# Other numbers in the table of TensorE's filler matmuls

## The chip, the cores and the metric

The kernel runs as one program on all eight cores of one Trainium2 chip. The cores form two dies, cores 0 to 3 and cores 4 to 7. Every core works on its own batches and none waits for another, but the eight spans differ, and the time that counts is that of the slowest core, in microseconds (us) on the device. TensorE's clock is granted at one of two levels, 2.4 GHz (shown as 1.00 in the profile) and 1.2 GHz (shown as 0.50).

## The reference

Two blocks in a row on 64 sequences of 64 tokens with 256 channels; `ctx` is a second input of the same shape.

```python
def L0(ctx, x, mask):                       # cross attention and an MLP
    h = concat([ctx, x], axis=1)            # 128 keys
    q = x @ q_w + q_b; k, v = split(h @ kv_w + kv_b)
    attn = softmax(where(mask, q @ k.T / 16, -inf)) @ v        # 16 heads of 16
    out = rmsnorm(attn @ out_w + out_b + x) * postnorm_w
    return gelu(out @ mlp_w1 + mlp_b1) @ mlp_w2 + mlp_b2 + x

def L1(x, state):                           # RWKV block, 32 heads of 8
    xa = layernorm(x); sx = shifted(xa) - xa
    xk, xw, xv, xr, xg = xa + sx * (maa_stack + tanh((xa + sx * maa_x) @ maa_w1) @ maa_w2)
    w = exp(-exp(time_decay + tanh(xw @ td_w1) @ td_w2))
    r, k, v, g = xr @ Wr.T, xk @ Wk.T, xv @ Wv.T, silu(xg @ Wg.T)
    for t in range(64):                     # per head, s is 8x8
        a = k[t] outer v[t]; out[t] = r[t] @ (u * a + s); s = a + w[t] * s
    x1 = x + (groupnorm(out) * g) @ Wo.T
    xc = layernorm(x1); sx2 = shifted(xc) - xc
    rr = sigmoid((xc + sx2 * ffn_maa_r) @ Wfr.T); kk = relu((xc + sx2 * ffn_maa_k) @ Wfk.T) ** 2
    return x1 + rr * (kk @ Wfv.T)
```

## The kernel before, in words

Each core has eight sequences, in two groups (0 and 1) of four; a group is 256 columns (tokens), its 256 channels lie as two halves on 128 partitions. All data is float32 but for the mask and a block of ones.

The work is cut into named pieces, and five written-out orders (`PE_ORDER`, `ACT_ORDER`, `DVE_ORDER`, `POOL_ORDER`, `SP_ORDER`) say in which order each engine takes them, the two groups interleaved. `0:v1` is piece v1 of group 0. Engines wait for each other by semaphores alone. The eight banks of PSUM, where TensorE writes, are dealt out by the table `BANKS`; `opened(g, name)` makes TensorE wait until the last user of that bank has freed it.

Pieces that matter here:

- At the start group 0's `q`, `k0`, `k1`, `v1`, `v0` project the inputs (lines 441, 466, 473), each behind the load of its weights; `sc0`, `sc1` are the attention scores (lines 507, 511), on which the softmax on VectorE and ScalarE starts.
- In the middle `R`, `vb1` (line 643, the outer products, which needs banks that the scans of VectorE free), `coef` (line 658, behind a product `rk` of GpSimd).
- Late, for group 0: `cen1`, `gvar1`, `cen2`, `gvar2` are the group norm in two halves of the columns. `cen` (line 667) takes out the mean, ScalarE squares it (line 856, `gsq`), `gvar` (line 672) sums the squares, ScalarE makes the inverse root (lines 698 and 700), VectorE applies both (`gn`, line 1096, and `og`, lines 1102 and 1105). `gvar1`, `cen2`, `mean1` and `var2` follow each other in the same bank, bank 0, which `sum2` on VectorE (line 1090) frees for `gvar1`. Then `O1`, `O2` project (line 441), VectorE adds the residual and sums halves (`res`, line 1110, `hm`, line 995, on which the pieces `mean1` and `mean2`, line 446, wait), and so on to the last block. Beside it VectorE runs the state scans of group 1 (line 1078).

Between the pieces stand filler matmuls that compute nothing that is used: ones times ones, bf16, 128x512, written into the bank that the next piece will overwrite.

```python
            def multiply_ones(n, to):
                for _ in range(n):
                    mm(to, ones_bf[:, :], ones_bf[:, :].unsqueeze(1).broadcast_to([P, 4, P]), start=True, stop=True)
...
                if (g, piece) in WARM:
                    pe.wait_ge(fills.sem, 1)
                    multiply_ones(WARM[g, piece], opened(g, OPENS[piece][0]))
```

So the fillers of a piece run after its bank is free and before the piece waits for its own input. The table `WARM` (line 136) says how many stand before which piece.

Of the kernel before, what the change touches and what calls it, by code (L numbers as in the profile page):

```python
# [132 lines left out]
0:rs3 1:xm0 1:xm1 0:rs4 1:xm2 0:rs5 0:rs6 0:rs7 1:xm3 1:xm4 1:rk 1:rs0 1:rs1 1:rs2 1:rs3 1:rs4 1:rs5 1:rs6 1:rs7"""  # L133
SP_ORDER = """0:h 0:loadq 0:s0 1:s0 0:loadk 0:loadc 0:mask 0:loadv 1:h 0:loadm 0:loado 0:loadf 1:mask 0:loadw 0:row0 0:loadr 0:row1 1:row0 1:row1 0:store1 0:store2
1:store1 1:store2"""
WARM = {(0, "q"): 17, (0, "mean0"): 2, (0, "vb1"): 2, (0, "coef"): 5, (1, "maa"): 2, (0, "mean1"): 8, (0, "var2"): 2, (1, "var2"): 6}

# [33 lines left out]
def build(nc, hT, maskT, stT, s0T, W, W2, MAA2, TD2, VEC, MATS, out):  # L173
# [3 lines left out]
    with ExitStack() as ctx:  # L177
# [250 lines left out]
        def _(pe):  # L428
            mm = nc.tensor.matmul

            def opened(g, name):

                for before in BEFORE[g, name]:
                    taken(pe, *before)
                return bank(g, name)
# [12 lines left out]
# [5 lines that stand above are left out]
            def piece_of(g, piece):  # L453
# [3 lines that stand above are left out]
                if piece in ("q", "k0", "k1", "v0", "v1"):  # L457
# [788 lines left out]
```

## Time and profile before

| what | us |
|---|---|
| median of 3 runs (lowest, highest) | 167.61 (167.52, 168.78) |
| the profiled execution | 168.94 |
| span of its slowest core, core 1 | 167.1 |
| spans of its eight cores | 161.5 to 167.1 |
| TensorE busy on core 1 | 147.6 |
| VectorE, ScalarE, GpSimd busy on core 1 | 98.2, 97.2, 51.0 |
| filler matmuls on core 1 | 44, busy 13.1 |

The span runs from a core's first to its last instruction; 1.84 us of the execution's time lie outside of it. Busy time of TensorE holds fillers too, and a matmul takes twice as long at 1.2 GHz.

### The profile page before, as it was taken

The page shows a single profiled execution, that of the slowest core. Times are in us where ns is not written, and L with a number is a line of the kernel's source. Part 1 is how long each engine was busy: PE and PEld are TensorE (multiplying, and loading weights), DVE is VectorE, ACT ScalarE, POOL GpSimd, SP SyncE. Part 2 cuts the span into 40 slices and gives each one's busy share as a digit, 9 for nine tenths or more (in the row PEclk, how much of TensorE's full clock was granted, in tenths as well). Part 3 has the DMA queues.
Part 4 walks back from the last instruction along what each step waited for, and adds up shares of the span by engine and source line. Part 5 has one row for each costly group of instructions (what it writes and reads, how often), then busy time and mean ns, then how long its engine had stood idle before and what let it go on. Part 6 is the DMA issues. An engine that isn't in the chain of part 4 may idle for free.

```text
span 167.1 us, 2914 instructions; the slowest of 8 cores (161.5 to 167.1 us)
## 1 busy us (share of the span) xinstructions
PE 147.6 (88%) x1040; PEld 106.4 (64%) x1040; DVE 98.2 (59%) x213; ACT 97.2 (58%) x295; POOL 51.0 (31%) x52
## 2 busy tenths in 40 slices
PE   7986998989989999899999988769995949999691
PEld 2634666878868888588787663437452417698490
DVE  0100549437585222633056299999898996797833
ACT  3070499979969953559122895107314905589680
POOL 1000072812704400000044409579859550000000
PEclk9997799999999999999999999999999995699999
DMA  5989999400000000000000000000000000001102
GB/s 142 194 117 316 338 345 287 165 4 1 1 6 0 0 4 2 0 0 0 4 0 0 0 0 4 0 0 0 4 0 2 0 2 0 0 6 31 31 0 63
DMA packets 5006, 8.65 MB, mean 52 GB/s; under 512 B 1344, under 2 KB 3584, under 8 KB 4864
## 3 DMA queue, kind: packets, MB, share of 16 engines
q1 hardware_dynamic: 4992, 8.47, 17.9%
q8 instruction: 8, 0.13, 0.4%
q14 instruction: 6, 0.05, 0.1%
HBM read 7.94 MB, written 0.52 MB: 51 GB/s over the span
## 4 chain that ended last, share of the span: by engine, by line
PE 50%; DVE 14%; ACT 14%; POOL 7%; issue 6%; DMA 5%; SPq 2%; DVEq 0%; ACTq 0%; POOLq 0%
PE psum L441 18%; PE psum L560 9%; DMA w_sb<-W 5%; ACT probs L743 5%; PE psum L473 4%; PE psum L521 3%; POOL rs L1166 3%; PE psum L507 3%; POOL xm L1147 3%; DVE st L1078 3%; PE psum L446 2%; ACT L710 2%; PE psum L533 2%; DVE psum L1071 2%; POOL z L1153 2%
## 5 line engine op out<-in xcount | busy, mean ns | idle before, releaser
L1137 POOL TENSOR_TENSOR probs<-probs,rsum 128x512 f32<-128x512 f32 x16 | 16.6, 1042 | 39.4 <-DVE rsum L951 39.4
L743 ACT ACTIVATE probs<-psum,neg_max 128x128 f32<-128x128 f32 x64 | 23.0, 444 | 3.7 <-DVE neg_max L946 3.7
L1166 POOL TENSOR_TENSOR rs<-st,rr 128x512 f32<-128x512 f32 x16 | 20.1, 1272 | 11.9 <-ACT rr L704 7.0
L1147 POOL TENSOR_TENSOR xm<-tmp,xs 128x512 f32<-128x512 f32 x10 | 11.6, 1181 | 31.7 <-DVE tmp L1059 29.5
L1078 DVE TENSOR_TENSOR_SCAN st<-decay,psum 128x512 f32<-128x512 f32 x16 | 19.0, 1207 | 0.2
L743 ACT ACTIVATION_READ_ACCUMULATOR probs<-psum,neg_max 128x1 f32 x64 | 17.7, 285 | 0.0
L441 PE MATMUL psum<-xm,w_sb 128*128 128x256 f32 x64 | 15.3, 387 | 1.1 <-POOL xm L1147 1.0
L946 DVE TENSOR_REDUCE neg_max<-psum 128x4 f32<-128x512 f32 x16 | 10.2, 679 | 8.7 <-PE psum L511 8.7
L441 PE MATMUL psum<-y,w_sb 128*128 128x256 f32 x64 | 14.8, 382 | 0.5 <-DVE y L981 0.4
L560 PE MATMUL psum<-hid,w_sb 128*128 128x256 f32 x64 | 15.2, 385 | 0.1
L441 PEld LDWEIGHTS psum<-xm,w_sb 128*128 128x128 f32 x64 | 11.7, 190 | 5.4 <-POOL xm L1147 2.9
L710 ACT ACT_TABLE_LOAD x11 | 14.1, 1283 | 0.2
L451 PE MATMUL psum<-ones_bf 128*128 128x512 bf16 x44 | 13.1, 441 | 1.0 <-POOL ones_bf L1127 1.0
L441 PEld LDWEIGHTS psum<-y,w_sb 128*128 128x128 f32 x64 | 11.9, 190 | 2.7 <-issue 0.7
L560 PEld LDWEIGHTS psum<-hid,w_sb 128*128 128x128 f32 x64 | 11.8, 190 | 2.5 <-issue 1.0
L1071 DVE TENSOR_TENSOR psum<-psum,kk 128x504 f32<-128x504 f32 x16 | 10.3, 681 | 2.4 <-ACT psum L842 1.2
L1059 DVE SCALAR_TENSOR_TENSOR tmp<-psum,vec,sx 128x256 f32<-128x256 f32 x16 | 6.8, 475 | 6.5 <-PE psum L591 5.7
L446 PE MATMUL psum<-hsum,mats 128*128 128x128 f32 (+1 forms) x24 | 6.9, 377 | 4.0 <-DVE hsum L995 3.1
L473 PE MATMUL psum<-w_sb,h_sb 128*128 128x256 f32 x32 | 8.4, 409 | 2.0 <-DMA w_sb<-W 2.0
L451 PEld LDWEIGHTS psum<-ones_bf 128*128 128x128 bf16 x44 | 4.7, 111 | 7.3 <-issue 3.5
L521 PE MATMUL psum<-mats,probs 128*128 128x128 f32 x64 | 8.8, 276 | 0.2
L776 ACT ACTIVATE hid<-psum,vec 128x256 f32<-128x256 f32 x16 | 6.6, 472 | 3.8 <-PE psum L560 3.8
(129 smaller groups left out, 267.4 us busy)
## 6 DMA issues: line engine op xcount, KB each, us to landing
w_sb<-W SPq DMA_DIRECT2D x1, 1504.0 KB, 16.8
w_sb<-W SPq DMA_DIRECT2D x1, 1280.0 KB, 10.6
h_sb<-hT SPq DMA_DIRECT2D x2, 512.0 KB, 6.3
w_sb<-W SPq DMA_DIRECT2D x1, 1024.0 KB, 13.9
w_sb<-W SPq DMA_DIRECT2D x3, 256.0 KB, 5.2
w_sb<-W SPq DMA_DIRECT2D x1, 768.0 KB, 12.5
maa_sb<-MAA SPq DMA_DIRECT2D x1, 512.0 KB, 9.7
out<-x SPq DMA_DIRECT2D x4, 128.0 KB, 2.1
```

Of the source, the lines that this page charges most:

```text
L441: last = mm(to[:, n * width:(n + 1) * width], w(name, k, m * P, m * P + P), rhs[k], start=(k == 0), stop=(k == 1))
L451: mm(to, ones_bf[:, :], ones_bf[:, :].unsqueeze(1).broadcast_to([P, 4, P]), start=True, stop=True)
L473: last = mm(to[:, i * C:(i + 1) * C], h_sb[:, g, k, 2 * n + i, :], w("v", k), start=(k == 0), stop=(k == 1))
L521: last = nc.tensor.transpose(to[:, n * P:(n + 1) * P], probs[:, u % PROBS, n, :], mat("ident"))
L560: last = mm(to[:, m * T:(m + 1) * T], w2_sb[:, 2 * n + i, m * P:(m + 1) * P], hid[:, n % 2, i, :], start=(n == 0 and i == 0 and m == 0), s ...
L710: sc.preload_act_table_set(table)
L743: last = fn(probs[:, u % PROBS, n, :], bank(g, f"s{u}")[:, n * P:(n + 1) * P], ACT.Exp, bias=neg_max[:, u % PROBS, n:n + 1], accum_out=sum ...
L1071: tt(states(g, n)[:, :, 1:S], states(g, n)[:, :, 1:S], batches(flat(kk[g]))[:, :, 0:S - 1], ALU.mult).then_inc(kv_made.sem, 1)
L1078: nc.vector.tensor_tensor_scan(st[:, n % STATES, :], decay[g][:, :, :, :].rearrange("p h b s -> p (h b s)"), bank(g, f"b{n}"), 0.0, ALU.mu ...
L1137: tt(probs[:, u % PROBS, :, :], probs[:, u % PROBS, :, :], rsum[:, u % PROBS, :].unsqueeze(2).broadcast_to([P, 4, KEYS]), ALU.mult).then_i ...
L1147: tt(xm[:, k % XM, :, :].rearrange("p h (b s) -> p (h b) s", b=GB), tmp[:, k % TMP, :, :].rearrange("p h (b s) -> p (h b) s", b=GB), xs[0] ...
L1166: tt(rs[:, (RH * g + n) % RS, :], st[:, n % STATES, :], flat(rr[g]), ALU.mult).then_inc(rs_made.sem, 1)
```

## The change

Eight entries of `WARM` become ten, 44 fillers become 52. No piece, bank or order of any engine changes.

```diff
-WARM = {(0, "q"): 17, (0, "mean0"): 2, (0, "vb1"): 2, (0, "coef"): 5, (1, "maa"): 2, (0, "mean1"): 8, (0, "var2"): 2, (1, "var2"): 6}
+WARM = {(0, "q"): 17, (0, "v1"): 3, (0, "coef"): 4, (1, "maa"): 2, (0, "gvar1"): 2, (0, "cen2"): 1, (0, "mean1"): 13, (0, "mean2"): 1, (0, "var2"): 2, (1, "var2"): 7}
```

TensorE at the start of the program, before (17 fillers, `q`, `k0` and `k1`, `v1`, the scores of `sc0`):

```order
L451 MATMUL psum<-ones_bf 128x512 x17
L441 MATMUL psum<-h_sb,w_sb 128x256 x4
L466 MATMUL psum<-h_sb,w_sb 128x512 x4
L473 MATMUL psum<-w_sb,h_sb 128x256 x4
L507 MATMUL psum<-kt,qt 128x128 x16
```

and after the change:

```order
L451 MATMUL psum<-ones_bf 128x512 x17
L441 MATMUL psum<-h_sb,w_sb 128x256 x4
L466 MATMUL psum<-h_sb,w_sb 128x512 x4
L451 MATMUL psum<-ones_bf 128x512 x3
L473 MATMUL psum<-w_sb,h_sb 128x256 x4
L507 MATMUL psum<-kt,qt 128x128 x16
```

Three fillers stand between `k1` and `v1`.

TensorE in group 0's group norm, before (`cen1`, `gvar1`, `cen2`, `gvar2`, group 1's first gather `ga0`, `O1`, 8 fillers, `mean1`, group 1's `ga1`, `O2`, `var1` and `mean2`):

```order
L667 MATMUL psum<-gt,mats 128x256
L672 MATMUL psum<-og,same 128x256
L667 MATMUL psum<-gt,mats 128x256
L672 MATMUL psum<-og,same 128x256
L652 MATMUL psum<-rs,heads 32x512 x4
L441 MATMUL psum<-og,w_sb 128x128 x4
L451 MATMUL psum<-ones_bf 128x512 x8
L446 MATMUL psum<-hsum,mats 128x128
L652 MATMUL psum<-rs,heads 32x512 x4
L441 MATMUL psum<-og,w_sb 128x128 x4
L446 MATMUL psum<-hsum,mats 128x128 x2
```

and after the change:

```order
L667 MATMUL psum<-gt,mats 128x256
L451 MATMUL psum<-ones_bf 128x512 x2
L672 MATMUL psum<-og,same 128x256
L451 MATMUL psum<-ones_bf 128x512
L667 MATMUL psum<-gt,mats 128x256
L672 MATMUL psum<-og,same 128x256
L652 MATMUL psum<-rs,heads 32x512 x4
L441 MATMUL psum<-og,w_sb 128x128 x4
L451 MATMUL psum<-ones_bf 128x512 x13
L446 MATMUL psum<-hsum,mats 128x128
L652 MATMUL psum<-rs,heads 32x512 x4
L441 MATMUL psum<-og,w_sb 128x128 x4
```

Two fillers stand before `gvar1`, one before `cen2`, and thirteen in place of eight before `mean1`; one more stands further on, before `mean2`.

## Rows read from the trace of the kernel before

**Rows 1.** Spans and mean granted TensorE clock of single cores.

```profile
core 0: 161.8 us, clock 1.000
core 1: 167.1 us, clock 0.969
...
core 3: 166.4 us, clock 0.979
core 4: 166.2 us, clock 0.977
...
core 7: 164.4 us, clock 0.987
```

**Rows 2.** Core 1, TensorE's timeline: start, duration, instruction, [idle before it, releaser].

```profile
8.28 3.60 PE L466 MATMUL psum<-h_sb,w_sb 128*128 128x512 f32 x8
13.91 2.72 PE L473 MATMUL psum<-w_sb,h_sb 128*128 128x256 f32 x8 [2.03 <-DMA w_sb<-W]
16.55 2.05 PE L507 MATMUL psum<-kt,qt 32*128 32x128 f32 x32
```

**Rows 3.** Core 0, TensorE's timeline at the same place.

```profile
12.35 1.89 PE L473 MATMUL psum<-w_sb,h_sb 128*128 128x256 f32 x8
14.17 1.17 PE L507 MATMUL psum<-kt,qt 32*128 32x128 f32 x32
```

**Rows 4.** The same matmuls of v1 on cores 3, 4 and 7, in that order.

```profile
13.83 3.28 PE L473 MATMUL psum<-w_sb,h_sb 128*128 128x256 f32 x8 [2.27 <-DMA w_sb<-W]
...
13.90 2.56 PE L473 MATMUL psum<-w_sb,h_sb 128*128 128x256 f32 x8 [1.97 <-DMA w_sb<-W]
...
14.88 1.99 PE L473 MATMUL psum<-w_sb,h_sb 128*128 128x256 f32 x8 [2.17 <-DMA w_sb<-W]
```

**Rows 5.** Stretches, busy by engine (instructions), clock: twice core 1, then core 7.

```profile
15.00:18.00 3.00, 3.00 (x30) 2.19 (x31) 0.00 (x0) 0.60 (x1) 0.00 (x0) 0.51 1.04 277
...
138.00:144.00 6.00, 5.59 (x20) 4.35 (x21) 4.37 (x15) 3.19 (x8) 0.00 (x0) 0.50 0.00 0
...
129.50:132.50 3.00, 3.00 (x13) 1.07 (x13) 2.96 (x7) 2.96 (x4) 0.90 (x2) 0.50 0.00 0
```

**Rows 6.** Core 1, TensorE's timeline, group norm of group 0 and after.

```profile
127.26 0.67 PE L672 MATMUL psum<-og,same 128*128 128x256 f32 x2 [0.82 <-DVE gt L1090]
128.50 0.70 PE L667 MATMUL psum<-gt,mats 128*128 128x256 f32 x2 [0.57 <-ACT og L698]
129.67 0.70 PE L672 MATMUL psum<-og,same 128*128 128x256 f32 x2 [0.47 <-ACT og L856]
...
132.43 1.89 PE L451 MATMUL psum<-ones_bf 128*128 128x512 bf16 x8
136.45 0.49 PE L446 MATMUL psum<-hsum,mats 128*128 128x128 f32 x2 [2.13 <-DVE hsum L995]
```

**Rows 7.** Core 1, ScalarE's (first row) and VectorE's timeline beside it.

```profile
129.24 0.38 ACT L856 ACTIVATE og<-psum 128x256 f32<-128x256 f32 x1 [0.34 <-PE psum L667]
...
130.19 0.40 DVE L1096 TENSOR_TENSOR gate<-psum,gate 128x256 f32<-128x256 f32 x1
...
135.15 1.25 DVE L995 TENSOR_TENSOR hsum<-x 128x128 f32<-128x128 f32 x1
```

**Rows 8.** Core 1, TensorE's timeline before mean0, vb1 and coef.

```profile
70.00 0.70 PE L446 MATMUL psum<-hsum,mats 128*128 128x256 f32 x2 [0.56 <-DVE hsum L995]
...
100.41 1.13 PE L643 MATMUL psum<-vr,sel 32*128 32x504 f32 x8 [0.61 <-DVE st L1078]
...
103.28 1.13 PE L658 MATMUL psum<-z,bonus_w 128*128 128x256 f32 x4 [0.56 <-POOL z L1153]
```

**Rows 9.** Core 1, TensorE's timeline: group 0's mean2, group 1's var2, what follows.

```profile
140.77 0.79 PE L446 MATMUL psum<-hsum,mats 128*128 128x128 f32 x2 [0.41 <-DVE hsum L995]
...
156.43 0.49 PE L446 MATMUL psum<-hsum,mats 128*128 128x128 f32 x2 [0.87 <-DVE hsum L1010]
157.48 2.05 PE L441 MATMUL psum<-hid,w_sb 128*128 128x128 f32 x16 [0.56 <-DVE hid L903]
```

## The prediction, made blind

> **What bounds the kernel now.** I read the spans and clocks of the cores first [rows 1], since the time is the slowest core's. They fall into two sorts. Core 0, and cores 2, 5 and 6, which look like it, have TensorE at full clock from start to end. Cores 1, 3, 4 and 7 show a mean clock below 1 and take longer, core 1 by 167.1 - 161.8 = 5.3 us. The work is the same on all, so the next view is TensorE's timeline of the two sorts, side by side.
>
> They part at group 0's `v1`. On core 0 it begins at 12.35 with no idle time before it and takes 1.89, and the scores take 1.17 [rows 3]. On core 1 TensorE ended `k1` at 11.88 and waited 2.03 us for the v weights; then `v1` took 2.72 and the scores 2.05 [rows 2], and the stretch view shows the granted clock at 0.51 from 15 to 18 us, the lower level of 1.2 GHz [rows 5]. So core 1 loses 13.91 - 12.35 = 1.56 us to the late load, which the change does not touch, and (2.72 - 1.89) + (2.05 - 1.17) = 1.71 us to the clock that fell after the wait. Cores 3 and 4 waited 2.27 and 1.97 us and slowed as well (3.28 and 2.56 in place of 1.89); core 7 waited 2.17 and did not (1.99), but its weights came latest, at 14.88 [rows 4].
>
> The rest of core 1's lag, 5.3 - 1.56 - 1.71 = 2.0 us, must come later, and the stretch view has it: from 138 to 144 us the clock is at 0.50 again [rows 5]. Ahead of it TensorE ran 8 fillers and then stood 2.13 us before `mean1` [rows 6]. After that TensorE is what the rest waits for. Core 7's clock fell elsewhere: at 129.5 to 132.5 it is at 0.50 [rows 5], right behind the three waits of the group norm, which on core 1 are 0.82, 0.57 and 0.47 us close together [rows 6]. It cost core 7 nothing: it is 14.88 - 12.35 = 2.53 us late at `v1` and 164.4 - 161.8 = 2.6 us late at the end, because the wait before `mean1` that followed took it up.
>
> So two falls of TensorE's clock bound the slowest core, and which cores are caught is chance: seven of the eight have those 2.13 us before `mean1`, and only cores 1, 3 and 4 slow after it. Without falls the cores would end between 161.8 and 164.4.
>
> **The change, part by part.** A filler at full clock costs at most 1.89 / 8 = 0.24 us [rows 6].
>
> *Three fillers before `v1`.* They need 3 x 0.24 = 0.7 us, and on cores 1, 3, 4 and 7 they lie inside a wait for the DMA, so `v1` starts when it did, for nothing. What is left standing idle is 2.03 - 0.7 = 1.3 us on core 1 and 2.27 - 0.7 = 1.6 on core 3. No single idle stretch of 1.3 to 1.6 us appears in the rows. The nearest are these: 0.87 and 0.56 us, 1.43 together, close before and behind group 1's `var2` [rows 9], after which the clock stays at its full level, on every core; and 0.82 + 0.57 + 0.47 = 1.86 [rows 6], after which core 7's fell. Between the ends, a gain of nothing and the whole 1.71 us on core 1, I take the whole, as 1.3 is below the first of these; on core 3 with 1.6 it is open. On cores of core 0's sort the wait is absent, so the three fillers delay `v1` by 0.7 us, to 162.5 at the end for core 0 and 162.9 for the longest of them, still short of the slowest.
>
> *Two fillers gone before `mean0`, two before `vb1`, one of five before `coef`.* Each place waits for another engine for 0.56, 0.61 and 0.56 us behind its fillers [rows 8], so the waits get longer and nothing starts sooner: no gain. Idle time grows to about 1.0, 1.1 and 0.8 us. `vb1` itself and four fillers lie between the last two, so they don't add up to anything like 1.86 at one place. I take no fall there; one of core 1's price, 1.7 us, stays as the other end, in the range.
>
> *Two fillers before `gvar1` and one before `cen2`.* These are not free. The filler waits for the same bank as its piece, and it is the bank that ends the wait there: `gvar1` at 127.26 waits for line 1090 of VectorE, which frees bank 0, and `cen2` at 128.50 for ScalarE's line 698, which has read `gvar1` out of it [rows 6]. So the fillers run behind the waits and push the chain: `gvar1` by 0.47, `cen2` by 0.71, and the square of the second half on ScalarE, which ended at 129.24 + 0.38 = 129.62, to 130.33 [rows 7]. VectorE's `gn2` needs it and began at 130.19 [rows 7]; it slips by some 0.15 us. VectorE has hardly an idle moment from there to the sum at 135.15 for which `mean1` waits [rows 7], so 0.15 us lie on the path. Below that I see no end; above, the whole 0.71 if the order left VectorE nothing else to do, which is not so, since scans of group 1 stand between. What they buy is that core 7's three waits no longer lie so close, which by itself is worth nothing now.
>
> *Five more fillers before `mean1`.* `O1` is later by up to 0.7 with `gvar2`, so the fillers start near 133.1 in place of 132.43 and need 13 x 0.24 = 3.1 us: they end by 136.2, before 136.45 + 0.15, when the sum is there. They cost nothing, and idle time falls from 2.13 us to 0.4 to 0.8. That is less than any stretch after which the clock fell. It gives core 1 back its 2.0 us, core 3 by the same reckoning 166.4 - 161.8 - (13.83 - 12.35) - (early part, about 1.7) = 1.4.
>
> *One before `mean2`, one more before group 1's `var2`.* The waits there are 0.41 and 0.87 us [rows 9], each longer than the filler: free. If that cover were gone, 0.24 us each.
>
> **The sum.** Without falls core 1 ends at 167.1 - 1.71 - 2.0 + 0.15 = 163.5, cores 3 and 4 about there too, and core 7 at 164.4 + 0.15 = 164.55, because its weights came last. That makes core 7 the slowest, and the execution 164.55 + 1.84 = 166.4 in place of 168.94, 2.55 us less. The gain is not the 3.7 us of core 1, since core 7 has nothing to win. The median of before stands 1.33 below the profiled execution. Taking 2.55 off it gives 167.61 - 2.55 = 165.1; but falls differ from run to run, and what they leave bare does so less, which speaks for up to 166.4. I take the middle, **165.7 us**; alone this case runs from 165.0 to 166.5.
>
> **Rivals.**
>
> *One fall stays.* The wait for the v weights depends on the DMA, and on a core like core 3 1.6 us of it remain. For it: 1.6 lies between 1.43 (no fall) and 1.86 (a fall). Against: it takes the longest of the four waits. A core like core 3 then ends at 166.4 - 1.4 + 0.15 = 165.15, the execution at 167.0; beside runs without it the median is 166.2 to 167.2.
>
> *Core 7's slow stretch had a price.* If half-clock time always costs half of itself, its three microseconds or more at 0.50 hide 1.5 us, core 7 would end at about 163.0, and core 1 with 163.5 would be the slowest: 165.35 profiled, and 164.1 taken from the median, so 164.7. Against it is the 2.53 to 2.6 above. The Trainium skill states this rule in "TensorE: Matmul & The Clock Gate", section Terms: the penalty is about the throttled time times one minus the granted share. The early stretch of core 1 agrees with it (3 us at half clock or somewhat more, 1.71 lost), the late one does not: 6 us or more, of which the rule makes at least 3, and 2.0 lost, since TensorE waits in it.
>
> *The fillers do not hold the clock.* If TensorE's clock falls for a wait of another kind than idle time, as core 7's 2.17 us without a fall might hint, everything stays: 167.61 plus 0.15, 167.8. Against it: the only places where the clock fell before the end are behind the longest idle time.
>
> *Fillers at half clock delay `mean1`: slower.* If the clock falls behind the group norm as on core 7, but later, thirteen fillers run at half clock and need 13 x 0.48 = 6.2 us. They begin at 133.1 at best and end at 139.3, 2.7 us after the sum of VectorE is there. On a core without other falls, 163.5 + 2.7 = 166.2, about as slow as now; on one that has lost 1.7 at `v1` it is 167.9, 169.7 for the execution. It decides from the point at which more than two or three of the thirteen fall into the slow stretch, as at full clock only 0.4 to 0.8 us are left. Against: the fillers before `gvar1` and `cen2` spread the three waits that lead to it.
>
> **How the numbers follow.** The forecast gets 0.58, one fall staying 0.22, the price on core 7 0.08, fillers without effect 0.07, the slow fillers 0.05. A change of less than about 1% (1.7 us) is what a measurement of this kernel can hardly tell from none; the bound is 165.9. Below it lie two thirds of the forecast's case (0.40), all of the third case (0.08) and a little of the first rival (0.04): faster 0.52. Slower by over 1% is most of the last case and some of the unknown costs, 0.05; the rest is 0.43. From 164.6 to 167.2 the range leaves out the last two rivals and a little below.
>
> **What would show it.** In the profile of the changed kernel, a granted clock of 1.00 on all cores up to the last matmul; on late cores a wait of 1.3 to 1.6 us before `v1`, then `v1` in 1.9 us and not 2.6 to 3.3; a wait of 0.4 to 0.8 before `mean1`; `gn2` 0.1 to 0.2 us later against the scan before it; the slowest core one with the latest v weights, at 163.5 to 164.6. A fall behind 1.3 us or less would prove the reasoning wrong, as would a `mean1` that waits for no one but its fillers.

## The result and the profile after

The changed kernel takes 165.88 us, median of 4 runs (165.56 to 166.12), against 167.69 before (four runs now). The ratio is 0.9878, 95% interval 0.9831 to 0.9924: faster by 1.2%. All medians, ratios and counts, here and below, leave out executions in which cores stood near a clock of 0.83 throughout, and executions over 1.5% longer than the fastest of the same kernel on the same chip, and by the second rule the kernel before loses 14 of its 45 otherwise kept executions in the experiments below and looks faster there than it is.

The profiled execution took 166.04 us. The view of the cores, which answers to [rows 1]:

```profile
core 0: 162.4 us, clock 1.000
core 1: 163.6 us, clock 0.996
core 2: 162.0 us, clock 1.000
core 3: 163.7 us, clock 1.000
core 4: 164.3 us, clock 0.996
core 5: 162.8 us, clock 1.000
core 6: 161.7 us, clock 0.999
core 7: 163.4 us, clock 1.000
```

No core shows a fall of the clock ahead of its last matmuls; the means of 0.996 come from the end, when TensorE has nothing left to do. The spans still differ by 2.6 us, and the slowest core is the one whose v weights came last. TensorE's timeline of core 4 shows it, the start first, then the group norm (start, duration, instruction, [idle before it, releaser]):

```profile
12.30 0.81 PE L451 MATMUL psum<-ones_bf 128*128 128x512 bf16 x3
14.61 1.99 PE L473 MATMUL psum<-w_sb,h_sb 128*128 128x256 f32 x8 [1.50 <-DMA w_sb<-W]
16.54 1.17 PE L507 MATMUL psum<-kt,qt 32*128 32x128 f32 x32
...
126.38 0.59 PE L451 MATMUL psum<-ones_bf 128*128 128x512 bf16 x2 [0.82 <-DVE gt L1090]
...
128.06 0.38 PE L451 MATMUL psum<-ones_bf 128*128 128x512 bf16 x1 [0.66 <-ACT og L698]
...
131.96 2.97 PE L451 MATMUL psum<-ones_bf 128*128 128x512 bf16 x13
135.62 0.49 PE L446 MATMUL psum<-hsum,mats 128*128 128x128 f32 x2 [0.69 <-DVE hsum L995]
```

Against [rows 2] and [rows 4], `v1` takes 1.99 us and the scores 1.17 although the core waited for its weights: both at full clock. Against [rows 6], the wait before `mean1` is 0.69 in place of 2.13. Two stretches of core 4 (busy time by engine, then the granted clock), at the places where core 1 had 0.51 and 0.50 in [rows 5]:

```profile
14.00:19.00 5.00, 4.39 (x47) 3.12 (x48) 1.16 (x2) 1.03 (x4) 0.00 (x0) 1.00 1.02 306
...
130.00:146.00 16.00, 14.50 (x93) 9.29 (x93) 15.25 (x36) 10.39 (x24) 3.76 (x3) 1.00 0.01 3
```

### The profile page after: what moved, and what is told of

It reads as the page before. It is cut to its first block, busy times and chain, and to the rows that moved or that the text cites. A ratio compares the mean times of both kernels' runs of the same rounds, so it can differ in the third digit from the quotient of the medians.

```text
span 164.3 us, 2931 instructions; the slowest of 8 cores (161.7 to 164.3 us)
## 1 busy us (share of the span) xinstructions
PE 145.4 (89%) x1048; PEld 104.0 (63%) x1048; DVE 98.2 (60%) x213; ACT 97.0 (59%) x295; POOL 51.1 (31%) x52
## 4 chain that ended last, share of the span: by engine, by line
PE 47%; DVE 15%; ACT 14%; POOL 7%; issue 6%; DMA 6%; SPq 3%; DVEq 0%; ACTq 0%; POOLq 0%
PE psum L441 18%; PE psum L560 9%; DMA w_sb<-W 6%; ACT probs L743 5%; PE psum L521 3%; PE psum L473 3%; DVE st L1078 3%; POOL rs L1166 3%; POOL xm L1147 3%; PE psum L446 2%; PE psum L507 2%; ACT L710 2%; PE psum L533 2%; DVE psum L1071 2%; POOL z L1153 2%
## 5 line engine op out<-in xcount | busy, mean ns | idle before, releaser
L451 PE MATMUL psum<-ones_bf 128*128 128x512 bf16 x52 | 15.3, 435 | 2.5 <-POOL ones_bf L1127 1.0
L451 PEld LDWEIGHTS psum<-ones_bf 128*128 128x128 bf16 x52 | 5.4, 109 | 10.7 <-issue 6.8
L473 PE MATMUL psum<-w_sb,h_sb 128*128 128x256 f32 x32 | 7.7, 382 | 1.5 <-DMA w_sb<-W 1.5
L446 PE MATMUL psum<-hsum,mats 128*128 128x128 f32 (+1 forms) x24 | 6.2, 342 | 3.0 <-DVE hsum L995 2.1
```

Source lines behind the costliest of these rows:

```text
L473: last = mm(to[:, i * C:(i + 1) * C], h_sb[:, g, k, 2 * n + i, :], w("v", k), start=(k == 0), stop=(k == 1))
```

## The experiments

Twelve kernels ran in three sets of four, each set on another chip together with the kernel before. The times foreseen went by the first chip's 167.69 for the kernel before; where its time differs, the ratios are what compares. Each kernel is timed against the kernel before on the same chip. The mean clock of each core is recorded in every run, so falls can be counted over many executions. In the profiles, a core with one stretch of 3 to 4 us at half clock is at about 0.986 to 0.990; one with two such stretches, or with a single one of some 7 us (core 5 of e1, core 2 of e9), is at 0.975 to 0.980, and core 1 of before, with one of each, at 0.969. A mean below 0.995 counts as a core with a fall; the end alone leaves 0.995 or more. The count does not tell where the clock fell, or how often.

| kernel | set | median us (lowest, highest) | ratio to before (95%) | cores with a fall |
|---|---|---|---|---|
| before | 1 | 169.5 (168.18, 170.56) | | 82 of 112 |
| e1, no fillers before v1 | 1 | 168.47 (167.28, 169.57) | 0.9954 (0.9907 to 1.0000) | 26 of 80 |
| e2, 8 before mean1 | 1 | 168.26 (167.59, 169.55) | 0.9953 (0.9900 to 1.0005) | 33 of 64 |
| e3, none in the group norm | 1 | 167.18 (166.36, 168.80) | 0.9897 (0.9803 to 0.9991) | 11 of 32 |
| e4, removed ones put back | 1 | 167.19 (166.25, 168.38) | 0.9892 (0.9816 to 0.9967) | 3 of 40 |
| before | 2 | 168.9 (166.92, 169.42) | | 45 of 64 |
| the changed kernel | 2 | 167.81 (166.47, 168.05) | 0.9936 (0.9877 to 0.9995) | 4 of 48 |
| e5, v weights early | 2 | 165.08 (164.70, 165.71) | 0.9798 (0.9732 to 0.9863) | 0 of 48 |
| e6, 8 before v1 | 2 | 166.42 (165.90, 167.03) | 0.9879 (0.9802 to 0.9955) | 0 of 40 |
| e7, start fillers only | 2 | 174.14 (173.56, 175.91) | 1.0370 (1.0202 to 1.0537) | 24 of 24 |
| before | 3 | 168.4 (166.92, 169.39) | | 50 of 72 |
| e8, e5 without v1's fillers | 3 | 164.03 (163.87, 164.48) | 0.9749 (0.9691 to 0.9807) | 0 of 40 |
| e9, before with e5's DMA order | 3 | 165.50 (164.28, 166.02) | 0.9825 (0.9754 to 0.9896) | 19 of 40 |
| e10, before with 13 before mean1 | 3 | 167.76 (166.22, 168.29) | 0.9949 (0.9901 to 0.9998) | 22 of 64 |
| e5 again | 3 | 164.97 (164.77, 165.34) | 0.9802 (0.9744 to 0.9860) | 0 of 48 |

**e1: without the fillers before v1.**

```diff
-WARM = {(0, "q"): 17, (0, "v1"): 3, (0, "coef"): 4, ...
+WARM = {(0, "q"): 17, (0, "coef"): 4, ...
```

> The changed kernel without its three fillers before v1, all else kept. Theory (a fall of the clock behind the wait for the v weights costs about 1.7 us on a late-load core, and the fillers prevent it): late-load cores wait 1.9 to 2.3 us before v1, on most of them the clock stands at half through v1 and the scores, the slowest core ends at 165.0 to 166.0 and the median is 166.8 to 167.6, ratio to before about 0.995 to 1.000; early-load cores end 0.6 us sooner, which nobody sees. Rival (the whole gain comes from the place before mean1): 165.9, ratio 0.988, as with the change.

Measured 0.9954, as the theory had it, and not the rival's 0.988. On this chip the loads are slower than in the first profile. TensorE's timeline of its cores 0 and 5, `v1` and on core 5 the scores:

```profile
14.74 1.99 PE L473 MATMUL psum<-w_sb,h_sb 128*128 128x256 f32 x8 [2.13 <-DMA w_sb<-W]
...
15.35 3.78 PE L473 MATMUL psum<-w_sb,h_sb 128*128 128x256 f32 x8 [3.51 <-DMA w_sb<-W]
19.06 2.09 PE L507 MATMUL psum<-kt,qt 32*128 32x128 f32 x32
```

Core 5 waits 3.51 us and then runs at about half the speed (3.78 in place of 1.89); it is the slowest core at 167.8. Core 0 waits 2.13 us and keeps full clock. So a wait of 2.1 us may bring a fall or not (cores 1 and 3 of before fell after 2.03 and 2.27, [rows 2, 4]).

**e2: 8 fillers before mean1.**

```diff
-(0, "mean1"): 13
+(0, "mean1"): 8
```

> The changed kernel with 8 fillers before mean1 in place of 13, all else kept. Theory (idle time before mean1 is what lowers the clock there): the wait before mean1 is 0.69 + 5 x 0.22 = 1.8 us, the clock falls behind it on some cores (in before 3 of 7 after 2.13 us), and a late-load core that is caught ends 1.1 to 2.0 us later; slowest core 164.8 to 166.0, median 166.6 to 167.6. Rival (the fillers before gvar1 and cen2 shorten that wait enough by themselves, as they push O1 back by 0.4 us): median 165.9.

The wait before `mean1` came out at 1.77 us, as reckoned, and half of the cores (33 of 64) meet a fall. TensorE's timeline and a stretch of core 0, which is at half clock from about 135.3 to 139:

```profile
129.99 1.89 PE L451 MATMUL psum<-ones_bf 128*128 128x512 bf16 x8
133.64 0.49 PE L446 MATMUL psum<-hsum,mats 128*128 128x128 f32 x2 [1.77 <-DVE hsum L995]
```

The stretch, with the granted clock third from the end of the row:

```profile
136.00:138.00 2.00, 2.00 (x9) 1.32 (x8) 1.17 (x4) 1.69 (x5) 0.00 (x0) 0.50 0.00 0
```

The median is 1.1 us over that of e4 in the same set, and the ratio of 0.9953 is in the span foreseen (166.6 to 167.6 over 167.69), but the ranges of the two overlap. What is shown is the number of cores with a fall: 33 of 64 against 3 of 40. The rival, that the group norm's fillers shorten that wait enough, falls by it.

Core 5 of this execution also shows how far the length of a wait is from deciding. It stood 3.19 us for the v weights, behind its three fillers, and its clock stayed full:

```profile
16.07 1.99 PE L473 MATMUL psum<-w_sb,h_sb 128*128 128x256 f32 x8 [3.19 <-DMA w_sb<-W]
```

**e3: no fillers in the group norm.**

```diff
-(0, "gvar1"): 2, (0, "cen2"): 1, (0, "mean1"): 13
+(0, "mean1"): 13
```

> The changed kernel without the two fillers before gvar1 and the one before cen2, all else kept. Theory: they cost 0.05 to 0.15 us on the path and hold the clock only for cores that meet the three waits as core 7 did in before; without them the three waits of 0.82, 0.57 and 0.47 us are back, the median is 165.7 to 165.9, and where the clock does fall there, some of the thirteen fillers run at half clock and push mean1 back by up to 2.7 us, so that single runs may reach 167. Rival (they guard a fall that costs on every run): median over 166.5.

The time is that of e4, so the rival of a fall that costs on every run is out; 11 of 32 cores fell somewhere, more than the 3 of 40. Two of the falls in its profile (cores 4 and 5) lie right behind the three waits of the group norm. That is the case of the slow fillers that the prediction priced. It is shown here on the profile of e10 (below), which has the same thirteen fillers before `mean1` and none in the group norm either. TensorE's timeline of its core 5, whose clock is at half from about 129 to 132.5, from `cen1` to `mean1`:

```profile
124.80 0.70 PE L667 MATMUL psum<-gt,mats 128*128 128x256 f32 x2
...
129.82 1.94 PE L652 MATMUL psum<-rs,heads 128*32 128x512 f32 x8
131.68 1.41 PE L441 MATMUL psum<-og,w_sb 128*128 128x128 f32 x8
132.93 2.97 PE L451 MATMUL psum<-ones_bf 128*128 128x512 bf16 x13
135.73 0.39 PE L446 MATMUL psum<-hsum,mats 128*128 128x128 f32 x2
```

Core 0 of the same execution, which has no fall:

```profile
124.69 0.70 PE L667 MATMUL psum<-gt,mats 128*128 128x256 f32 x2
...
131.37 2.97 PE L451 MATMUL psum<-ones_bf 128*128 128x512 bf16 x13
135.40 0.49 PE L446 MATMUL psum<-hsum,mats 128*128 128x128 f32 x2 [1.06 <-DVE hsum L995]
```

From `cen1` to `mean1` it is 135.73 - 124.80 = 10.93 us on core 5 and 10.71 on core 0 (in e3's own profile 10.90 on core 5 and 10.72 on core 1). The slow stretch fell on the gather and `O1`; all thirteen fillers ran at full clock again, and `mean1` followed them without a wait, 0.22 us late. So slow pieces ahead of the fillers delay `mean1` by 0.2 us. The 2.7 us of the prediction were for thirteen fillers that are themselves slow, and that was not met.

**e4: the removed fillers put back.**

```diff
-(0, "coef"): 4
+(0, "mean0"): 2, (0, "vb1"): 2, (0, "coef"): 5
```

> The changed kernel with the five removed fillers put back (two before mean0, two before vb1, five and not four before coef), 57 in all. Theory: they lie in waits for other engines, so their removal neither gave nor cost anything: 165.9, within 0.2 us of the changed kernel, clocks as there. Rival (a part of the gain is time that these fillers took on the path): 0.5 us or more slower, 166.4 and over.

The ratio is 0.9892 against 0.9878 on the first chip and 0.9936 for the changed kernel in the second set; the three intervals overlap, but the changed kernel did not run on the chip of e4. No cost of these fillers is seen. Taking them out brings no fall either: in the profile of the changed kernel the three waits on core 1 have grown to 1.00, 1.04 and 0.77 us ([rows 8]: 0.56, 0.61, 0.56), and the clock stays full behind them. One of e4's cores waited 2.12 us for the v weights behind its three fillers, and its clock fell (core 2: TensorE's row, then a stretch):

```profile
15.39 2.64 PE L473 MATMUL psum<-w_sb,h_sb 128*128 128x256 f32 x8 [2.12 <-DMA w_sb<-W]
```

```profile
17.00:19.50 2.50, 2.50 (x31) 1.85 (x33) 0.00 (x0) 0.60 (x1) 0.00 (x0) 0.50 1.04 321
```

Core 5 of the same execution shows a place that neither the prediction nor the change covers: it waited 2.19 us for the k weights, one piece earlier, and `k0` and `k1` took 5.40 us in place of 3.60. The core ends at 165.5.

```profile
10.12 5.40 PE L466 MATMUL psum<-h_sb,w_sb 128*128 128x512 f32 x8 [2.19 <-DMA w_sb<-W]
```

**The changed kernel on another chip.**

> The changed kernel itself, beside the next three, on the same chip as they. Theory: ratio to before 0.985 to 0.990. On a chip where the v weights come later than in the first profile (single cores waited 2.1 to 3.5 us for them in the runs with parts undone) three fillers are too few and the clock still falls at v1 on some late-load cores, where the mean clock is 0.986 to 0.990; no core shows the two falls (0.97 to 0.98) that most runs of before have. Rival (the clock after the change is the same on every chip, 0.996 or more on all cores): none of the 40 cores or more below 0.995.

Measured 0.9936, the theory's mechanism at a smaller gain than its 0.985 to 0.990, whose end at 0.990 lies in the interval. In 4 of the 6 executions counted the slowest core had one fall (166.0 to 166.2 us, clock 0.986 or 0.987); the rival of one clock picture on every chip is out. In the two without, the slowest core was at 164.7 and 164.9. A seventh, of 169.84 us, has core 7 at 168.1 and clock 0.980, as much half-clock time as two falls make, which the expectation had excluded; with it the median would be 167.87. The profile is of such a run. Its core 6:

```profile
12.09 0.81 PE L451 MATMUL psum<-ones_bf 128*128 128x512 bf16 x3
14.72 1.99 PE L473 MATMUL psum<-w_sb,h_sb 128*128 128x256 f32 x8 [1.82 <-DMA w_sb<-W]
```

1.82 us of idle time, and no fall. That longer waits for the v weights make the difference to the first chip fits e6, but is not shown apart from chance: it is four executions there against seven here, and no execution with a fall was profiled.

**e6: eight fillers before v1.**

```diff
-(0, "v1"): 3
+(0, "v1"): 8
```

> The changed kernel with 8 fillers before v1 in place of 3 (1.73 us in place of 0.65). Theory: no fall at v1 on late-load cores unless the weights take over 3.2 us; early-load cores start v1 1.1 us later (162 becomes 163), still inside the slowest core; on a chip with slow loads 0.5 to 1.5 us faster than the changed kernel, on one with fast loads the same within 0.3 us. Rival (the fillers land on the path as early cores decide the time): 1 us slower.

No core of 40 has a fall any more. The median is 1.4 us under that of the changed kernel on the same chip, and their ranges (165.90 to 167.03 and 166.47 to 168.05) overlap a little. The fastest core of a run rises to 162.9 (median), still under the slowest.

**e7: only the fillers at the start.**

```diff
-WARM = {(0, "q"): 17, (0, "v1"): 3, (0, "coef"): 4, (1, "maa"): 2, (0, "gvar1"): 2, ...
+WARM = {(0, "q"): 17}
```

> Only the 17 fillers at the start are left, the other 35 are gone. Theory: idle times of 2 us and more before mean1 (3.9 us there) and before v1, 1.9 before group 1's var2, 1.5 before coef; the clock falls two to four times on each core, on late ones 3 to 6 us are lost, slowest core 168 to 171, ratio to before 1.00 to 1.02. Rival (two falls at v1 and mean1 are all that can happen, as in before): ratio 1.00.

Even slower than foreseen: ratio 1.037. Every core meets several falls; the clock of core 7 falls at `v1`, at about 104.5 and near 138.5. Its waits (engine, line, what for: us in total, times, longest) and two stretches:

```profile
PE psum L446 <- DVE hsum L995: 5.3, 3, 3.9
PE psum L446 <- DVE hsum L1010: 2.9, 2, 2.2
PE psum L473 <- DMA w_sb<-W: 2.6, 1, 2.6
PE psum L658 <- POOL z L1153: 2.1, 2, 1.7
```

```profile
105.00:114.00 9.00, 7.39 (x39) 3.44 (x37) 5.83 (x10) 0.54 (x2) 2.97 (x4) 0.50 0.01 2
138.75:145.00 6.25, 4.60 (x19) 2.71 (x20) 4.15 (x9) 2.12 (x5) 1.45 (x2) 0.50 0.00 0
```

At 105 to 114 the half clock lasts over 9 us; at `v1` it was between 3 and 4. The kernel before has 27 fillers more than this one, and takes 3.6% less time.

**e5: the v weights loaded earlier.** All fillers stay; the DMA order changes.

```diff
-SP_ORDER = """0:h 0:loadq 0:s0 1:s0 0:loadk 0:loadc 0:mask 0:loadv 1:h 0:loadm 0:loado 0:loadf 1:mask 0:loadw
+SP_ORDER = """0:h 0:loadq 0:loadk 0:loadv 0:mask 1:h 0:loadc 0:loadm 0:loado 0:loadf 0:s0 1:s0 1:mask 0:loadw
```

> The changed kernel with the DMA issues in another order: k and v weights directly behind q, then the mask, group 1's inputs, and only then the matrices (320 KB); the two small loads of the initial states, needed at 94 us, go from third and fourth place to twelfth. Theory (what bounds the slowest core after the change is the late landing of the v weights, 1.2 to 2.5 us behind the early cores): they are issued 1.5 us sooner with 320 KB less ahead of them, late cores wait less than 1 us before v1, the spread of spans shrinks to about 1.5 us and the slowest core ends at 162.5 to 163.0: 1 to 2 us faster than the changed kernel. Rival (the loads share one bandwidth, and later loads then come too late): the gain is eaten by waits at the first transposes or at group 1's k1, within 0.5 us of the changed kernel.

Measured 165.08, 2.7 us under the changed kernel on the same chip and outside its range. No core of the profile waits for the v weights, none in any run falls, and the slowest core is at 162.9 to 163.9. The gain is larger than the 1 to 2 us foreseen; against the two executions of the changed kernel without a fall (166.47 and 166.71) it would be 1.5 us, so the rest goes with the falls that the changed kernel still has on this chip. The rival waits (transposes, group 1's `k1`) did not come. In TensorE's timeline of core 4, the slowest, `v1` follows its three fillers at once:

```profile
12.78 0.81 PE L451 MATMUL psum<-ones_bf 128*128 128x512 bf16 x3
13.43 1.89 PE L473 MATMUL psum<-w_sb,h_sb 128*128 128x256 f32 x8
```

**e8: the same without the fillers before v1.**

```diff
-WARM = {(0, "q"): 17, (0, "v1"): 3, (0, "coef"): 4, ...
+WARM = {(0, "q"): 17, (0, "coef"): 4, ...
```

> The kernel with the early v weights (e5), without the three fillers before v1, which no core needs any more if no core waits there. Theory: v1 starts 0.65 us sooner on every core, nothing falls, 0.5 to 0.65 us faster than e5, ratio to before about 0.976. Rival (the softmax on ScalarE, not v1, sets the time from there): no difference from e5. A wait for the v weights that comes back would show as a fall on single cores.

164.03 us against 164.97 of e5 on the same chip, the ranges apart: where nothing has to be waited for, the three fillers lie on the path. They were to cost 0.5 to 0.65 us, and 0.94 are measured; where the other 0.3 come from stays open. TensorE's timeline of core 4 and the spans of the cores:

```profile
9.14 3.60 PE L466 MATMUL psum<-h_sb,w_sb 128*128 128x512 f32 x8
12.57 1.89 PE L473 MATMUL psum<-w_sb,h_sb 128*128 128x256 f32 x8
```

```profile
core 0: 160.8 us, clock 1.000
...
core 3: 162.1 us, clock 1.000
core 4: 162.1 us, clock 0.996
```

This is the fastest version, 2.5% under the kernel before.

**e9: the kernel before with this DMA order.**

> The kernel before, with its own 44 fillers, and only the DMA order of e5. Theory: the wait at v1 and the fall behind it are gone on all cores, the wait of 2.1 us before mean1 and its fall (some 1 to 2 us) stay on most cores by chance; slowest core 163.5 to 164.5, ratio to before 0.982 to 0.988, 0.5 to 1 us slower than e5. Rival (the DMA order alone gives what e5 gives): the same as e5.

165.50 us, and 19 of 40 cores have a fall, none of the profiled ones at `v1`. On core 2 the wait of [rows 6] is there and the fall behind it too:

```profile
133.44 0.49 PE L446 MATMUL psum<-hsum,mats 128*128 128x128 f32 x2 [2.14 <-DVE hsum L995]
```

```profile
135.00:141.00 6.00, 5.58 (x21) 4.37 (x20) 4.26 (x14) 3.18 (x8) 0.00 (x0) 0.50 0.00 0
```

It has no fillers before `v1`, so its measure is e8, not e5: 165.50 - 164.03 = 1.5 us is what the rest of the change gives, and the ranges overlap by 0.2 us.

**e10: one entry of the change alone.**

```diff
-(0, "mean1"): 8
+(0, "mean1"): 13
```

> The kernel before with one entry of the change alone: 13 fillers before mean1 in place of 8. Theory: the late falls behind the wait before mean1 vanish (1.1 to 2.0 us on a core that is caught), the falls at v1 stay; cores with a mean clock under 0.984 become rare; ratio to before 0.990 to 0.996, about half of the change's gain; the change's fillers before v1 are the other half. Rival (one fall alone is hidden in the spread of the loads): ratio 0.985 as with the whole change.

0.9949, within the span foreseen. The profile shows no fall behind the wait before `mean1` on any core, one at `v1` (core 2, after 2.60 us, v1 in 2.59; it is the slowest at 166.3) and one behind the group norm (core 5). Cores below 0.984 are 6 of 64 against 14 of 72 in before: rarer, not gone. Falls at `v1` and behind the group norm can still meet on one core, or one can last long; which of the two these six had is not shown.

## Why the prediction was right, and where it was not

**Two falls bound the slowest core.** Shown by the counts of falls, less firmly by the times. Taking away either cure, at `v1` (e1) or before `mean1` (e2), brings falls back on a third to half of the cores and leaves a gain of 0.5%, where e4, with both, has 1.1% on the same chip; the later cure alone on the kernel before gives as little (e10). The intervals of these ratios overlap; what separates them is the count of falls. On the first chip the two together give 1.2%. A third place, the wait for the k weights, can add a fall of its own (e4, core 5).

**The early part, 1.71 us on core 1.** The whole of it was taken and came: `v1` in 1.99 us and scores in 1.17 on all late cores, after waits of up to 1.57 us. The reason given, that what is left lies under the 1.43 us after which no fall was seen, was too narrow. In the runs cores kept full clock after 1.82 us (second set), 2.13 (e1) and even 3.19 (e2), and others fell after 1.77 (e2, before `mean1`), 2.03 or 2.12. Over this range the length of the wait alone does not tell whether the clock falls. That cores with 1.50 and 1.57 us left kept it in the first profile was in part luck, as the prediction's first rival allowed.

**The late part.** The wait before `mean1` was to be 0.4 to 0.8 us and is 0.69; no fall follows it in any profile with thirteen fillers there. The free places are free: 0.40 us are left before `mean2` and 0.66 before group 1's `var2`.

**The fillers in the group norm, 0.15 us.** This term was mis-sized. ScalarE's square of the second half slips by 0.54 us, not 0.71, since a filler takes 0.22 us. `gn2` was to slip by 0.15. VectorE's timeline of core 4 gives its start and that of the sum:

```profile
129.32 0.42 DVE L1096 TENSOR_TENSOR gate<-psum,gate 128x256 f32<-128x256 f32 x1
...
134.30 1.26 DVE L995 TENSOR_TENSOR hsum<-x 128x128 f32<-128x128 f32 x1
```

Counted from `cen1`, at 124.86 on this core and 125.74 before, `gn2` comes after 4.46 us against 4.45 [rows 7], the sum after 9.44 against 9.41. The scan of group 1 ahead of it hides nearly all. From `cen1` to `mean1` it is 10.75 or 10.76 us on every core, before 10.70 or 10.71: 0.05 us of the path, a third of what was reckoned. From the start of `v1` to the end it is 164.3 - 14.61 = 149.7 us, before 164.4 - 14.88 = 149.5 on core 7, and over all cores without a fall the mean is longer by 0.1; the part of it outside of the group norm is no larger than the cores differ among each other, and stays open.

**The slowest core is the one with the last weights.** Right: core 4 with `v1` at 14.61 ends at 164.3, where 163.5 to 164.6 was named. The time outside the span is 1.74 us (1.84 before). The middle between 165.1 and 166.4 was a choice between two ways to carry the profiled gain over to the median. The median of 165.88 lies between them, 0.2 from the forecast; that it does is as much luck as reckoning.

**The rivals.** *One fall stays* was given 0.22 and is what happens on the second chip in 4 of the 6 executions counted, at a median of 167.81. The forecast held on the first chip; the prediction had this rival hang on one core's wait and not on the chip. *A price on core 7* (its 164.1 comes out as 164.0): refuted by the kernel before itself. From `cen1` to `mean1` core 7, with its slow stretch between them, needs 135.78 - 125.07 = 10.71 us, as core 1 does without it (136.45 - 125.74). TensorE's timeline of core 7:

```profile
125.07 0.70 PE L667 MATMUL psum<-gt,mats 128*128 128x256 f32 x2
...
135.78 0.49 PE L446 MATMUL psum<-hsum,mats 128*128 128x128 f32 x2 [0.70 <-DVE hsum L995]
```

With thirteen fillers such a fall costs up to 0.22 us there (e3, e10). A slow stretch is not paid in full either where waits lie in it: in e9 core 2 is at half clock for 6 us or more and ends 164.1 - 133.44 = 30.7 us after `mean1`, where core 0 of the same execution needs 161.9 - 133.30 = 28.6, so 2.1 are lost. Its row:

```profile
133.30 0.49 PE L446 MATMUL psum<-hsum,mats 128*128 128x128 f32 x2 [2.13 <-DVE hsum L995]
```

The rule of the Trainium skill ("TensorE: Matmul & The Clock Gate", section Terms), that the penalty is about the throttled time times one minus the granted share, would make at least 3 us of the 6 shown, as an estimate. The trace does not agree with it there. *Fillers that do not hold the clock*: refuted by e1, e2 and e7. *Slow fillers*: a stretch ahead of the fillers is seen in e3 and e10, at 0.2 us; one that begins late enough to meet the thirteen was not seen, so its 2.7 us are neither shown nor refuted.

## What to carry to other kernels

Look at the granted clock of every core, not only of the slowest: where equal work gives unequal spans, a clock that falls behind a wait of about 2 us on some cores can set the time, and covering one of two such places gave only half a per cent. A filler is free only inside a wait, so first ask whether the wait can be had away; here a better order of the loads alone gave 1.7% (e9) and the change alone 0.6 to 1.2%, and with that order the three fillers before `v1` were a cost (e8 without them 2.5%, e5 with them 2.0%). Idle time that depends on DMA differs from core to core and from execution to execution, so a count of fillers fitted to one trace may not fit the next.

## What the runs showed of the hardware beyond that

The late v weights mostly come to one of two neighbouring cores: in the first profile cores 1, 3, 4 and 7 wait and 0, 2, 5 and 6 don't, one of each pair (0, 1), (2, 3), (4, 5), (6, 7). In the second set's profile of the changed kernel both cores of the pair (2, 3) waited, 1.75 and 0.88 us. Which of the two is late changes: in e1 cores 0, 2, 5 and 6 waited. The last of all changes too: core 7 had its weights last in the profile of before, at 14.88, and core 4 in that of the changed kernel, at 14.61. Issuing the v weights ahead of 320 KB of matrices and two small loads took the wait away on all cores, in both sets in which it was tried.
